# A two-layer graph network: node bases spread by a matmul, x chunks in homes of their own, edge vectors in eight pieces

### Which function is being tuned?

```python
    rhat = edge_vec / (norm(edge_vec, keepdims=True) + 1e-12);  Y1 = sqrt(3) * rhat
    emb = _radial_embedding(edge_length)             # 8 Gaussians, zero beyond 1.0
    w = (silu(silu(emb @ w0 + b0) @ w1 + b1) @ w2 + b2).reshape(-1, 4, 32)
    xs, xv = node_feats[:, :32] @ W_up0, einsum('nmc,mk->nkc', v, W_up1)   # / sqrt(32)
    ss, vv = xs[senders], xv[senders]
    m0, m1 = w[:, 0] * ss, w[:, 1] * ss * Y1
    m2, m3 = w[:, 2] * vv, w[:, 3] * einsum('emc,ec->em', vv, Y1) / sqrt(3)
    msg = segment_sum([m0, m3, m1, m2], receivers)
    x = layernorm(x + msg @ W_out / 8 / 16)
    # layer 2: relu([x[src], x[dst], edge_attr] @ mW1 + mb1) @ mW2 + mb2, mean by receiver,
    # update network, layernorm, residual, layernorm
```

### Which lines change?

The x chunks are loaded in eight transfers of one or two chunks into x1n and gx, and staged for the store in eight slots of mid in place of four; SyncE takes over small loads from ScalarE. The bases and ranges of the groups, one per partition, are multiplied into a diagonal each, and a matmul of ones with both diagonals puts them in PSUM on all partitions; the stores to memory and the broadcast loads are gone. The clearing of the counts half of acc goes from GpSimd to VectorE in two halves, the placing of w0's parts from SyncE's to GpSimd's queue. An eighth of the edge vectors is loaded and normed ahead of the first group; the rest is loaded at group 1, its squares are summed in steps 1 to 7, one ScalarE instruction takes all roots at step 10, and the products follow in the odd steps 11 to 23.

```diff
+RANGE_BANK = 6
+X_LOADS = ((0, 1), (1, 1), (2, 2), (4, 2), (6, 2), (8, 1), (9, 2), (11, 2))
+STAGES = 8
+UNITS = 8
+UNIT_T = NT // UNITS
...
-        base_all = x1T[:, 3584:3584 + NG]
-        span_all = x1T[:, 3712:3712 + NG]
+        diag = x1T[0:NG, 3584:3584 + 2 * NG]
+        base_all, span_all = ps[:, RANGE_BANK, 0:NG], ps[:, RANGE_BANK, NG:2 * NG]
...
-        xt_in = [quad(mid_flat[s // 2][:, (s % 2) * 512:(s % 2) * 512 + 512]) for s in range(4)]
-        xt_stage = [quad(mid_flat[s // 2][:, 1024 + (s % 2) * 512:1536 + (s % 2) * 512])
-                    for s in range(4)]
+        xt_stage = [quad(mid_flat[s // 4][:, (s % 4) * 512:(s % 4) * 512 + 512])
+                    for s in range(STAGES)]
+        def x_home(n, count=1):
+            cols = slice((n - 9) % 2 * CHUNK, ((n - 9) % 2 + count) * CHUNK)
+            if n < 9:
+                return x1n_flat[:, n * CHUNK:(n + count) * CHUNK]
+            return flat(gx[(n - 9) // 2])[:, cols]
...
         def _(sp):
-            def load_xt(n, s, r):
-                if live(n - 4, NC):
-                    sp.wait_ge(xt_mm, n - 3)
-                sp.dma_start(xt_in[s], quad(a["x_t"][:, bass.ds(n * CHUNK, CHUNK)])).then_inc(
-                    xt_loaded[s], 16)
...
-            sp.dma_start(rhat[:], a["evec"]).then_inc(evec_in, 16)
+            def load_x(k):
+                n, count = X_LOADS[k]
+                if k >= 4:
+                    sp.wait_ge(xt_loaded[k % 4], 16)
+                sp.dma_start(x_home(n, count),
+                             a["x_t"][:, n * CHUNK:(n + count) * CHUNK]).then_inc(
+                                 xt_loaded[k % 4], 16)
...
+            for k in range(3, len(X_LOADS)):
+                load_x(k)
...
+            sp.dma_start(rhat[:, 0:UNIT_T, :], a["evec"][:, 0:UNIT_T, :]).then_inc(evec_in, 16)
+            sp.dma_start(dcol_i, a["dst_col"]).then_inc(dcol_in, 16)
...
                 if isinstance(n, int) and n == 1:
                     sp.wait_ge(rel_ready, 1)
                     sp.dma_start(rel_d, rel_row_b).then_inc(rel_out, 16)
+                    sp.wait_ge(evec_in, 16)
+                    sp.dma_start(rhat[:, UNIT_T:NT, :], a["evec"][:, UNIT_T:NT, :]).then_inc(
+                        evec_in, 16)
...
         def _(pool):
-            pool.memset(acc[:, 1, :], 0.0).then_inc(acc_cleared, 1)
+            pool.wait_ge(w0_split, 5)
+            for b, (_, k) in enumerate(combos):
+                pool.dma_start(w0_all[2 * NB * b:2 * NB * b + 2 * NB, :],
+                               w0_part[:, k, :]).then_inc(w0_placed, 16)
...
         def _(act):
-            def stage_xt(n, s, r):
+            def stage_x(n):
+                s = n % STAGES
                 act.wait_ge(xt_mm, n + 1)
-                if live(n - 4, NC):
-                    act.wait_ge(xt_stored[s], 16 * r)
+                if n >= STAGES:
+                    act.wait_ge(xt_stored[n % 4], 16 * (n // 4))
...
-                if isinstance(n, int) and n == 4:
-                    act.wait_ge(ranges_ready, 1)
-                    act.dma_start(base_f_d, small[0:NG, 0:1]).then_inc(ranges_out, 16)
-                    act.dma_start(span_d, small[0:NG, 2:3]).then_inc(ranges_out, 16)
-                    act.dma_start(base_i_d, small_i[0:NG, 0:1]).then_inc(ranges_out, 16)
-                if isinstance(n, int) and n == 7:
-                    act.wait_ge(ranges_out, 48)
-                    for dst, src in ((base_all, base_f_d), (span_all, span_d)):
-                        act.dma_start(dst, src.rearrange("g h -> (g h)").unsqueeze(0).broadcast_to(
-                            [P, NG])).then_inc(ranges_in, 16)
...
+            for n in range(NC):
+                stage_x(n)
+                if n == 4:
                     embed(0, 0)
...
-            act.activation(norm, norm, ACT.Sqrt).then_inc(norm_ready, 1)
-            act.preload_act_table(ACT.Silu)
+            act.activation(norm[:, 0:UNIT_T], norm[:, 0:UNIT_T], ACT.Sqrt).then_inc(norm_ready, 1)
...
+                if isinstance(n, int) and n == UNITS + 2:
+                    act.wait_ge(norm_sq, UNITS)
+                    act.activation(norm[:, UNIT_T:NT], norm[:, UNIT_T:NT], ACT.Sqrt).then_inc(
+                        norm_ready, 1)
...
+                if n == 8:
+                    pe.wait_ge(ranges_ready, 3)
+                    pe.matmul(ps[:, RANGE_BANK, 0:2 * NG], ones[0:NG, :], diag, start=True,
+                              stop=True).then_inc(ranges_spread, 1)
...
         def _(dve):
-            dve.tensor_copy(small_i[0:NG, 0:1], small[0:NG, 0:1])
+            dve.tensor_scalar(diag[:, 0:NG], ident[0:NG, 0:NG], small[0:NG, 0:1], None,
+                              ALU.mult).then_inc(ranges_ready, 1)
...
+            dve.tensor_scalar(diag[:, NG:2 * NG], ident[0:NG, 0:NG], span, None,
+                              ALU.mult).then_inc(ranges_ready, 1)
...
-            split(0)
-            dve.wait_ge(ranges_in, 48)
+            dve.memset(acc[:, 1, 0:NP // 2], 0.0).then_inc(acc_cleared, 1)
+            dve.wait_ge(ranges_spread, 1)
             dve.tensor_reduce(small[:, 8:9], span_all, AX, ALU.max).then_inc(dprep, 1)
+            dve.tensor_copy(base_sb[:], base_all[0:1, :]).then_inc(dprep, 1)
...
+            split(0)
+            dve.memset(acc[:, 1, NP // 2:NP], 0.0).then_inc(acc_cleared, 1)
+            def squares(k):
+                tiles = slice(k * UNIT_T, (k + 1) * UNIT_T)
+                dve.tensor_tensor(evec_sq[:, tiles, :], rhat[:, tiles, :], rhat[:, tiles, :],
+                                  ALU.mult).then_inc(vprep, 1)
+                dve.wait_ge(vprep, 5 + k if k else 2)
+                dve.tensor_reduce(norm[:, tiles], evec_sq[:, tiles, :], AX, ALU.add).then_inc(
+                    norm_sq, 1)
+            def units(k):
+                tiles = slice(k * UNIT_T, (k + 1) * UNIT_T)
+                done = UNITS + 1 + 3 * k if k else 2
+                dve.wait_ge(norm_ready, 2 if k else 1)
+                dve.tensor_scalar(norm[:, tiles], norm[:, tiles], 1e-12, None, ALU.add).then_inc(
+                    vprep, 1)
+                dve.wait_ge(vprep, done + 1)
+                dve.reciprocal(inv[:, tiles], norm[:, tiles]).then_inc(vprep, 1)
+                dve.wait_ge(vprep, done + 2)
+                dve.tensor_tensor(rhat[:, tiles, :], rhat[:, tiles, :], along(inv[:, tiles], 2, 3),
+                                  ALU.mult).then_inc(vprep, 1)
+                dve.wait_ge(vprep, done + 3)
...
+                    if isinstance(n, int) and 1 <= n < UNITS:
+                        if n == 1:
+                            dve.wait_ge(evec_in, 32)
+                        squares(n)
+                    if isinstance(n, int) and n % 2 == 1 and 1 <= (n - UNITS - 1) // 2 < UNITS:
+                        units((n - UNITS - 1) // 2)
```

More of the change, by code:

```diff
@@ L207, in gnn_kernel @@
         rel_d = dram("rel_d", [NG, GROUP], BF16)
-        base_i_d = dram("base_i_d", [NG, 1], I32)
-        base_f_d = dram("base_f_d", [NG, 1])
         cnt_d = dram("cnt_d", [1, NP])
         cnt_inv_d = dram("cnt_inv_d", [1, NP])
-        span_d = dram("span_d", [NG, 1])
         cnt_some_d = dram("cnt_some_d", [1, NP], BF16)
@@ L300, in gnn_kernel @@
         inv = x1n_flat[:, 4 * NT:5 * NT]
-        dcol_i = x1n_flat[:, 5 * NT:6 * NT].bitcast(I32)
+        dcol_i = dcol[:].bitcast(I32)
         drow_i = x1T[0:NG, 0:GROUP].bitcast(I32)
@@ L305, in gnn_kernel @@
         rel_row_b = x1T[0:NG, 3 * GROUP:3 * GROUP + GROUP // 2].bitcast(BF16)
-        base_all = x1T[:, 3584:3584 + NG]
-        span_all = x1T[:, 3712:3712 + NG]
+        diag = x1T[0:NG, 3584:3584 + 2 * NG]
+        base_all, span_all = ps[:, RANGE_BANK, 0:NG], ps[:, RANGE_BANK, NG:2 * NG]
         small = x1T[:, 3840:3856]
-        small_i = x1T[:, 3856:3858].bitcast(I32)
         w0_rest = x1T[0:2 * NB, 3872:3872 + P]
         lengths = x1n_flat[0:NG, 6 * NT:6 * NT + GROUP]
-        far = x1T[0:NG, 0:GROUP]
+        far = x1T[0:NG, 2 * GROUP:3 * GROUP]
         expand = x1T[0:NG, 4000:4000 + NE * P + NB]
@@ L383, in gnn_kernel @@
         drow_in, dcol_in, evec_in = sem("drow_in"), sem("dcol_in"), sem("evec_in")
-        dprep, ranges_ready, ranges_out, ranges_in = (
-            sem("dprep"), sem("ranges_ready"), sem("ranges_out"), sem("ranges_in"))
+        dprep, ranges_ready, ranges_spread = (
+            sem("dprep"), sem("ranges_ready"), sem("ranges_spread"))
         gen_ready, rel_ready, rel_out = sem("gen_ready"), sem("rel_ready"), sem("rel_out")
@@ L470, in _ @@
         def _(sp):
-            def load_xt(n, s, r):
-                if live(n - 4, NC):
-                    sp.wait_ge(xt_mm, n - 3)
-                sp.dma_start(xt_in[s], quad(a["x_t"][:, bass.ds(n * CHUNK, CHUNK)])).then_inc(
-                    xt_loaded[s], 16)
[L477 to L485, removed]
-                if isinstance(n, int) and n == 7:
-                    for k in range(2):
```

(136 more changed lines are left out.)

### Where does the old version spend its time?

One profiled execution on the slowest core, in us unless ns is written; L12 is line 12 of the kernel. 1 busy time (PEld: TensorE's weight loads), 2 busy tenths in 40 slices (PEclk: granted clock), 3 DMA queues, 4 the chain that ended last, 5 costly groups with the idle time before them and its releaser, 6 DMA issues.

```text
span 2201.7 us, 33492 instructions
## 1 busy us (share of the span) xinstructions
PE 1618.3 (74%) x10547; PEld 1365.7 (62%) x10649; DVE 1313.2 (60%) x2086; ACT 533.7 (24%) x670; POOL 1602.6 (73%) x1692
## 2 busy tenths in 40 slices
PE   3888887878888878788765666666677665766676
PEld 3666666767677767677655656555566555655564
DVE  6767776666756666667643434455455455455567
ACT  3233322222221222223222221222222222222222
POOL 4777777777777777777757777777777777777774
PEclk7898999999999999899988787888777888787787
DMA  8333232222223222232222222222222222222221
GB/s 200 83 99 87 80 87 79 68 77 80 73 73 81 69 74 81 68 82 79 82 61 61 62 59 62 59 67 65 58 66 63 62 65 63 62 64 65 67 64 51
DMA packets 156585, 162.31 MB, mean 74 GB/s; under 512 B 62164, under 2 KB 127240, under 8 KB 156384
## 3 DMA queue, kind: packets, MB, share of 16 engines
q0 software_dynamic: 53568, 109.16, 18.9%
q1 hardware_dynamic: 71459, 36.82, 6.1%
q10 hardware_dynamic: 31485, 15.39, 2.6%
HBM read 142.44 MB, written 18.76 MB: 73 GB/s over the span
## 4 chain that ended last, share of the span: by engine, by line
POOL 53%; issue 26%; DVE 7%; DMA 6%; PE 5%; DVEq 1%; ACT 1%; POOLq 1%; SPq 0%; ACTq 0%
POOL gx L819 32%; POOL gx L737 21%; DMA gx<-x_table,ids 5%; DVE mid L1868 2%; PE ps L1270 1%; PE ps L1238 1%; DMA x_table<-mid 1%; DVE mid L1870 1%; DVEq L1829 1%; DVE mid L1873 1%; DVE dot L1865 1%; DMA emb_in<-emb_d 1%; DVE mid L1861 0%; DVE prod L1859 0%; POOLq L140 0%
## 5 line engine op out<-in xcount | busy, mean ns | idle before, releaser
L737 POOL DMA_INDIRECT gx<-x_table,ids x831 | 791.1, 952 | 292.8 <-issue 246.5
L819 POOL DMA_INDIRECT gx<-src_table,ids x831 | 790.6, 951 | 270.2 <-issue 264.7
L1270 PE MATMUL ps<-onehot,mid 128*128 128x128 f32 x3324 | 393.3, 277 | 2.1 <-DVE acc L1833 1.2
L1270 PEld LDWEIGHTS ps<-onehot,mid 128*128 128x128 f32 x3324 | 385.4, 194 | 8.7 <-issue 5.8
L1238 PE MATMUL ps<-w,hid 128*128 128x128 f32 x1664 | 253.2, 317 | 183.5 <-DMA emb_in<-emb_d 118.6
L2132 DVE TENSOR_TENSOR mid<-ps,gx 128x1024 f32<-128x1024 f32 x103 | 126.1, 1224 | 357.6 <-DMA gx<-src_table,ids 356.8
L1496 PEld LDWEIGHTS ps<-bwin,onehot_t 128*128 128x128 f32 x1648 | 301.9, 283 | 58.7 <-issue 58.7
L1496 PE MATMUL ps<-bwin,onehot_t 128*128 128x128 f32 x1648 | 328.4, 380 | 0.0
L1483 PE MATMUL ps<-rel_in,ones_bf 1*128 1x512 bf16 x208 | 78.1, 462 | 327.3 <-DMA rel_in<-rel_d 281.0
L1859 DVE TENSOR_TENSOR prod<-gx,ps 128x768 f32<-128x768 f32 (+1 forms) x105 | 99.2, 945 | 294.3 <-DMA gx<-x_table,ids 294.3
L1238 PEld LDWEIGHTS ps<-w,hid 128*128 128x128 f32 x1664 | 246.3, 230 | 41.4 <-ACT hid L955 38.3
(11 more groups left out here) (225 smaller groups left out, 1512.8 us busy)
## 6 DMA issues: line engine op xcount, KB each, us to landing
gx<-x_table,ids POOLq DMA_INDIRECT x831, 2.6
gx<-src_table,ids POOLq DMA_INDIRECT x831, 2.5
emb_in<-emb_d SPq DMA_DIRECT2D x208, 48.0 KB
bwin<-dst_table SPq DMA_DIRECT2D x104, 62.5 KB
emb_d<-onehot_t SPq DMA_DIRECT2D x39, 128.0 KB, 2.7
mid<-in_x_t SPq DMA_DIRECT2D x13, 256.0 KB, 5.9
x_table<-mid ACTq DMA_DIRECT2D x13, 256.0 KB, 6.0
ids<-in_ids SPq DMA_DIRECT2D x208, 8.0 KB, 1.6
```

Source lines behind the costliest of these rows:

```text
L737: pool.indirect_dma_start(out=gx[s][:, t, :], out_offset=None, in_=x_table, in_offset=bass.IndirectOffsetOnAxis(ap=ids[s][:, t:t + 1], axi ...
L819: pool.indirect_dma_start(out=gx[s][:, t, :], out_offset=None, in_=src_table, in_offset=bass.IndirectOffsetOnAxis(ap=ids[s][:, t:t + 1], a ...
L1270: mm = pe.matmul(outs[c], mid[s][:, t, c * F:c * F + F], onehot[s][:, t, :], start=(t == 0), stop=(t == stop - 1))
```

### How fast was the old version?

| what | value |
|---|---|
| median of 3 runs | 2204.09 us (2203.71 to 2205.44) |
| profiled execution, its time and its span | 2203.45 us, 2201.7 us |
| busy PE / DVE / ACT / POOL | 1618.3 / 1313.2 / 533.7 / 1602.6 us |
| chain that ended last | POOL 53%, issue 26%, DVE 7%, DMA 6%, PE 5% |
| gathers of layer 1 and of layer 2 | 831 each, mean 952 and 951 ns |
| first gather starts at | 47.67 us |
| busy share of the DMA engines, 0 to 24 us and 24 to 48 us | 0.86 and 0.86 |

### What did the forecast say?

The prediction took GpSimd's issue of 831 gathers a layer as the bound: 2204.1 us, less 9.2 for an earlier first gather, plus 0.5 for VectorE's fuller early steps, gave 2195.4 us, range 2189.5 to 2201.

### Did it help?

Faster: a run takes 0.65% less time than it did.

| | before | after |
|---|---|---|
| median (4 runs each) | 2204.77 us | 2190.19 us (2189.58 to 2191.93) |
| ratio, 95% interval | | 0.9935 [0.9917, 0.9952] |
| profiled execution, its time and its span | 2203.45, 2201.7 us | 2191.93, 2190.1 us |
| first gather starts at | 47.67 us | 33.64 us |
| first to last gather of layer 1 | 1057.65 us | 1057.09 us |

The kernel became 0.65% faster, 14.6 us by the medians. The profiled execution of the changed kernel is the longest of its four runs. The rows on gathers are starts read from the timeline and their differences.

A forecast was written before the change was run, and what follows sets the result against it.

The forecast's parts named there:

- the prologue counts one for one: Before the first gather at 47.67 us: GpSimd's gathers bound the kernel, so an earlier first gather saves equal time.
- the input ring: Prologue: only four homes for x chunks delay the last store to x_table, for which the first gather waited 25.2 us.
- The transfers then set the pace: Prologue with all chunks loaded at once: transfers of 19 and 17 us plus 2.5 us startup end at about 38.5 us.
- Freeing ScalarE's queue from the round trip of the bases: Prologue: ScalarE's queue no longer carries the bases' round trip; named beside loading all chunks at once, without its own size.
- The squares beside the gathers cost what the long product gave back: Later gathers: rhat's product in eight pieces no longer stretches one by 2.4 us; squares beside gathers cost about as much.
- VectorE's fuller steps: Some fourteen early steps: VectorE gets an estimated 1 us more in each, for which 0.5 us is added in all.
- The way to a slower kernel: VectorE's early steps overrun a group's 10 us, holding GpSimd 0.9 us in fourteen steps, 12.6 us: 2207.5 us; slower 0.04.

### Why the time was right and its reason only in part

The main cause of the measured outcome: the three small stores of node bases and ranges, 104 numbers of 4 bytes each, no longer stand in ScalarE's queue among the stores to the node table, and GpSimd's clearing of half the accumulator no longer runs beside VectorE's making of the edge lengths, so the first gather of layer 1 starts at 33.64 instead of 47.67 us. With three such stores put back into the changed kernel and nobody waiting for them until long after, the first gather started at 44.40 us, 10.8 of the 14.0 us later, and the ratio to the kernel before was 0.9967 instead of 0.9935. Issuing them kept ScalarE for 2.1 us; for the rest, stores to the node table landed late, and ScalarE waited 9.1 us more for them. In the kernel before, removing the stores alone gave a first gather at 46.93 us, holding the clearing back alone 51.37 us, and both together 38.25 us: each pays only with the other. No run put the clearing back into the changed kernel.

- **The end is set by GpSimd's chain of gathers, and the prologue counts one for one.** Right. The first gather came 14.03 us earlier, layer 1's gathers took 0.6 us less, layer 2's 1.0 us more, the stretch between them 2.0 us more, the tail the same: 11.6 us of span in the profiled executions. The stretch between the layers, whose code the change doesn't touch, lay between 20.4 and 23.4 us over the kernels run, and the medians differ by 14.6 us; so the 2.0 us lie within what it varies by and need be no cost of the change.
- **"What delays that store is the input ring."** This step failed. With homes of their own for the x chunks as the only change to the kernel before, the first gather started at 48.46 us, ratio 0.9990 [0.9981, 1.0], and nothing was gained. With the bases spread by diagonals and a matmul and the clearing held back, but the ring of four homes kept, it started at 38.25 us, ratio 0.9956, and with homes of their own on top of those at 36.41 us. The ring is worth 1.8 us, and the other two together 9.4; 2.8 us were not split up. The row read, TensorE waiting 6.14 us for an x load, was true, but a load that is late in a held-up queue looks the same as one that was issued late. The rate of the queues tells them apart: from 22 to 27 us they moved 21 GB/s at 78% busy.
- **The transfers then set the pace, and end at 38.5 us.** The first gather started at 33.64 us: mis-sized by 4.9 us, and right only for a part of the way. The sum took 17 us of all engines for the 3.53 MB of ScalarE's queue from the profile before (28.5% of 60 us). That share held the hold-up itself. In the changed kernel nearly the same bytes took 19.1% of 60 us, 11.5 us: 5.5 us less, more than the whole miss. SyncE's queue took 16.7 us until the first gather (5.27 MB), where 19 were counted. The two make some 7.9 us less than forecast, and the last 3 us of those were not gained, for the transfers didn't set the pace to the end: the engines were busy throughout from 2.5 to 25 us, but only 67% of the time in the last 8.6 us, in which ScalarE staged the last chunks and the last stores landed.
- **Freeing ScalarE's queue from the round trip of the bases** was named in half a sentence and given no time of its own. It was half of the main cause, and 10.8 us when the stores were put back.
- **GpSimd's clearing beside VectorE** was not named. VectorE's clamp of the lengths took 6.54 us beside the clearing and 0.69 us without it; with the clearing held back just long enough, the next cast took 5.68 us in place of 0.22. With the stores gone, holding it back brought the first gather from 46.93 to 38.25 us. Alone that change gave nothing (ratio 1.000, first gather 3.7 us later), since the queues were held up anyway; and the diagonals alone gave 0.7 us (ratio 0.9987), since VectorE then stood some 8 us, until the clearing ended, in two instructions ahead of the lengths, the first of them the product for a diagonal.
- **The squares beside the gathers cost what the long product gave back, plus 0.5 us for VectorE's fuller steps.** Too careful by 1.1 us: layer 1's gathers took 0.6 us less, and the waits of a gather for VectorE's messages became fewer, 51 for 63, none longer than 1.8 us. The way to a slower kernel, steps too full for the 10 us of a group, didn't come about.

The forecast of 2195.4 us with 2189.5 to 2201 held the measured 2190.19 us near its lower edge: the direction and the chain were right, and the reason for most of the gain was another. That the measured time lay in the range owes something to luck: the sum reached its 9.2 us of the 14.0 through the input ring, worth 1.8 us, and through a transfer time that held the hold-up it didn't see.

What the Trainium skill says beside this: "DMA: Bandwidth & Descriptors", section Specifications, states that below 512 B the DMA engines do a read-modify-write. The runs show that small stores are dear, 10.8 us for 312 numbers in this place; they don't show by what mechanism, nor whether their size, their scatter or their number counts. "SBUF — State Buffer", section "SBUF: two separate sides", states that VectorE, in some forms of instruction, and GpSimd share a pair of ports as an exclusive lock: whichever starts first keeps it for the whole instruction, and the other waits. The trace agrees that one waits the other out: the cast that began 0.06 us behind the clearing took 5.68 us. On who goes first it differs: in the kernel before, the clamp began by the record 0.3 us ahead of the clearing and still ended 0.6 us after it. Why the first to start waited, the records leave open.

### What carries over to other kernels?

Read the DMA share and the GB/s together: a high share at a low rate is a queue held up, a low share at a low rate is one with nothing to carry, and a late load looks alike in both. Numbers that lie one per partition and are wanted on all partitions were better spread here by a small matmul (0.52 us) than stored element by element in a queue that carries large transfers. When several gates stand one behind the other, parts tried alone can show nothing, as here: take one part out of the finished change instead, and add parts in pairs.

### What did the runs show of the hardware?

- Three stores of 104 4-byte elements each took 16 us until their reading back could start (16.7 and 19 us in two variants), and the packets of the same queue from 22 to 27 us averaged 0.36 us instead of 0.027 us. Transfers beside them landed late, those issued up to 0.8 us ahead of them included: stores of the same queue after up to 17.3 us, loads in SyncE's queue after up to 15.8 us.
- While a clearing of 128x6656 numbers on GpSimd ran, 5.67 us, VectorE instructions beside it ended only after it had ended: a clamp of 104x1024 (6.54 us instead of 0.69), a product of 104x104 (7.94 us instead of 0.27), a subtraction of 104x1024 (8.29 us instead of 0.74) and a cast of 16x128 (5.68 us instead of 0.22). The first three began ahead of it by the record.
- Beside a VectorE product of two SBUF inputs of 2.76 us one gather took 3.36 us; beside products of squares of 0.48 us, 1.11 and 1.25 us instead of 0.94. No run takes the product alone away.
- TensorE's granted clock was 0.52 and 0.50 (1.2 GHz) in the 3 to 4 us behind idle stretches of 3.3 and 6.1 us; the 32 matmuls of four chunks took 6.08 us at 0.50 and then 0.75, and 3.73 us at 1.00 (2.4 GHz).
